# Row maxima through a line in DRAM that accumulating DMAs add to the logits, with a new order of loads and steps

## The diff under test

The maxima are negated on VectorE, written by a GpSimd DMA as one line of 512 numbers to DRAM, and four GpSimd DMAs of 1 MB add that line, broadcast over partitions and blocks, to LT. The products with ones, the diagonals, the copy and the four VectorE subtractions are gone. The own batch is loaded in two halves, the qkv weights come on the same queue behind it, and phi's quarters and the other batches then alternate. The copy of the first transposed tokens on ScalarE is in two halves. The plan's order is new, with the steps maxB and sub still in its text: maxB now marks the place of the DMAs on GpSimd, and sub marks nothing.

```diff
 PLAN_TEXT = """
-    warm0 stats0 norm0 wq phi0 xT0 phi1 warm1 phi2 qkv0 L0 stats1 stats2 norm1 qkv1 norm2 qkv2 stats3 phi3 L1
-    qkv3 rmsA xT1 L2 xT2 rmsB rmsC split0 L3 L4 split1 values D0 D1 norm3 D2 stackT0 stats4 stats5 stackT1 L5
-    stackT2 stackT3 L6 xT3 warm2 norm4 A0 norm5 A1 L7 D3 stats6 A2 A3 pv0 xT4 D4 A4 stats7 A5 pv1 D5 A6 A7 pv2
-    norm6 D6 xT5 A8 norm7 A9 pv3 yT0 D7 D8 max1 xT6 A10 A11 max2 pv4 D9 D10 xT7 pv5 A12 A13 D11 D12 max3 pv6 A14
-    A15 max4 D13 D14 D15 A16 max5 A17 max6 own pv7 D16 D17 yT1 D18 D19 squares Y0 A18 max7 A19 pv8 Y1 disp0 D20
-    D21 D22 D23 maxT disp1 D24 D25 maxB low0 pv9 A20 A21 D26 D27 low1 D28 D29 sub0 disp2 slots0 A22 A23 low2 D30
-    D31 D32 D33 A24 A25 pv10 pv11 y0 disp3 D34 low3 D35 comb0 D36 D37 D38 D39 D40 D41 disp4 A26 A27 slots1 D42
-    yT2 sub1 D43 D44 pv12 A28 A29 low4 Y2 D45 D46 pv13 A30 sub2 A31 pv14 y1 pv15 disp5 D47 sub3 D48 D49 yT3 D50
-    comb1 low5 D51 Y3 D52 fin D53 slots2 D54 D55 comb2 tail y2 C0 C1 disp6 C2 low6 AOT disp7 C3 low7 slots3 C4
-    y3 C5 proj comb3 C6 out C7
+    stats0 norm0 wq xT0 stats1 phi0 warm0 warm1 qkv0 phi1 qkv1 norm1 warm2 qkv2 qkv3 phi2 stats2 rmsA norm2 L0
+    L1 L2 rmsB rmsC xT1 values split0 phi3 L3 L4 L5 xT2 L6 split1 D0 stackT0 stats3 stackT1 D1 warm3 stackT2
+    stats4 stackT3 norm3 stats5 D2 A0 warm4 xT3 norm4 A1 A2 D3 L7 A3 norm5 pv0 A4 A5 xT4 stats6 D4 A6 pv1 pv2 A7
+    norm6 A8 xT5 D5 stats7 D6 A9 A10 pv3 A11 xT6 D7 norm7 yT0 D8 D9 D10 xT7 A12 A13 pv4 D11 max1 D12 D13 D14
+    disp0 D15 low0 D16 D17 pv5 pv6 max2 A14 own A15 D18 D19 D20 disp1 D21 D22 D23 squares Y0 D24 max3 pv7 A16
+    low1 A17 D25 D26 disp2 D27 A18 A19 max4 slots0 D28 D29 yT1 D30 D31 max5 D32 D33 D34 max6 D35 pv8 A20 sub0
+    A21 A22 pv9 max7 y0 A23 A24 pv10 disp3 D36 D37 maxT D38 low2 pv11 A25 A26 Y1 low3 D39 disp4 D40 D41 D42
+    slots1 sub1 yT2 A27 A28 pv12 y1 A29 pv13 A30 A31 disp5 low4 maxB D43 D44 D45 pv14 pv15 yT3 sub2 low5 Y2 D46
+    comb0 D47 D48 Y3 D49 D50 D51 disp6 fin slots2 D52 D53 AOT D54 D55 comb1 comb2 proj sub3 tail low6 C0 C1
+    disp7 y2 C2 comb3 low7 C3 slots3 C4 y3 out C5 C6 C7
 """
...
-BANK_WORK = [s for s in PLAN if s[0] in ("xT", "qkv", "stackT", "Y", "slots", "y", "maxT", "maxB", "AOT", "proj")]
+BANK_WORK = [s for s in PLAN if s[0] in ("xT", "qkv", "stackT", "Y", "slots", "y", "maxT", "AOT", "proj")]
...
+        max_line = nc.dram_tensor("max_line", (TT, P), F32, kind="Internal").ap()
...
-            sp.dma_start(x[:], x_own.rearrange("(p t) c -> p t c", t=TT)).then_inc(x_in, 16)
-            for c in range(CH):
-                sp.dma_start(phi_raw[:, c * CW:(c + 1) * CW], phi[:, c * CW:(c + 1) * CW]).then_inc(phi_in[c], 16)
-            for j in range(OTHERS):
-                sp.dma_start(x_stage[:, j], x_rest[j].rearrange("(p t) c -> p t c", t=TT)).then_inc(rest_in[j], 16)
+            for pair in range(2):
+                ts = slice(2 * pair, 2 * pair + 2)
+                sp.dma_start(x[:, ts], x_own.rearrange("(p t) c -> p t c", t=TT)[:, ts]).then_inc(x_in[pair], 16)
+            sp.dma_start(wq_raw, wq_t).then_inc(wq_in, 16)
+            for k in range(OTHERS):
+                if k < CH:
+                    sp.dma_start(phi_raw[:, k * CW:(k + 1) * CW], phi[:, k * CW:(k + 1) * CW]).then_inc(phi_in[k], 16)
+                sp.dma_start(x_stage[:, k], x_rest[k].rearrange("(p t) c -> p t c", t=TT)).then_inc(rest_in[k], 16)
...
-                pe.wait_ge(xTh_out, 1)
+                pe.wait_ge(half_out if t < TT // 2 else xTh_out, 1)
...
-            def maxima_to_all(step):
-                dst = bank_slot(step)
-                pe.wait_ge(consts, 3)
-                pe.wait_ge(diag_out, TT)
-                for t in range(TT):
-                    last = nc.tensor.matmul(dst[:, t * P:(t + 1) * P], ones[:], diag[:, t, :], start=True, stop=True)
-                last.then_inc(bank_filled, 1)
...
-                copy(xT_h[:, step[1], :], bank_at(k)[:]).then_inc(xTh_out, 1)
+                if step[1] == 0:
+                    copy(xT_h[:, 0, 0:NT // 2], bank_at(k)[:, 0:NT // 2]).then_inc(half_out, 1)
+                    copy(xT_h[:, 0, NT // 2:NT], bank_at(k)[:, NT // 2:NT]).then_inc(xTh_out, 1)
+                else:
+                    copy(xT_h[:, step[1], :], bank_at(k)[:]).then_inc(xTh_out, 1)
...
             def combine_weights(c):
-                act.wait_ge(shift_out, c + 1)
+                act.wait_ge(shift_in[c], 16)
...
-            act.dma_start(wq_raw, wq_t).then_inc(wq_in, 16)
...
-                dve.wait_ge(ident_out, 2)
-                for t in range(TT):
-                    nc.vector.tensor_scalar(diag[:, t, :], ident[:], row_max[:, t:t + 1], None, ALU.mult).then_inc(diag_out, 1)
-
-            def maxima_copy(step):
-                src = bank_full(step)
-                nc.vector.tensor_copy(max_all, src).then_inc(bank_read, 1)
-
-            def subtract_max(c):
-                read_done(dve, ("maxB", 0))
-                part = LT[:, c * SUB:(c + 1) * SUB, :]
-                nc.vector.tensor_tensor(part, part, max_all.unsqueeze(1).to_broadcast([P, SUB, NT]), ALU.subtract).then_inc(shift_out, 1)
+                nc.vector.tensor_scalar(row_max[:], row_max[:], -1.0, None, ALU.mult).then_inc(rmax_out, 1)
...
+            def subtract_max():
+                gp.wait_ge(rmax_out, 1)
+                nc.gpsimd.dma_start(max_line.rearrange("t p -> p t"), row_max[:], allow_slow_non_contiguous=True).then_inc(line_out, 16)
+                gp.wait_ge(line_out, 16)
+                line = max_line.rearrange("t p -> (t p)").unsqueeze(0).unsqueeze(0).to_broadcast([P, SUB, NT])
+                for c in range(CH):
+                    nc.gpsimd.dma_start(LT[:, c * SUB:(c + 1) * SUB, :], line, accum_op=ALU.add).then_inc(shift_in[c], 16)
```

More of the change, by code:

```diff
@@ L141, in program @@
         disp_l = nc.alloc_sbuf_tensor_at("disp_l", [P, 2, TT, CW], F32R, offset=at_acc)
-        ident, ident16, ones = sb("ident", [P, P]), sb("ident16", [P, P], F16), sb("ones", [P, P])
+        ident, ident16 = sb("ident", [P, P]), sb("ident16", [P, P], F16)
         x = sb("x", [P, TT, C])
@@ L168, in program @@
         inv_Z = sb("inv_Z", [P, TT])
+        max_line = nc.dram_tensor("max_line", (TT, P), F32, kind="Internal").ap()
         AO = work[:, 0]
         AOT = dx[:, 0].rearrange("p t c -> p (t c)")
-        diag = top[:, 1].rearrange("p (t m) -> p t m", t=TT)
-        max_all = top[:, 0]
         xn_h, xn_l = xn_split[:, 0], xn_split[:, 1]
@@ L185, in program @@
         pvb = ctx.enter_context(nc.psum_tensor("pvb", [P, 512], F32))
-        x_in, wq_in, wp_in, bias_in = sem("x_in"), sem("wq_in"), sem("wp_in"), sem("bias_in")
+        x_in = [sem("x_in0"), sem("x_in1")]
+        wq_in, wp_in, bias_in = sem("wq_in"), sem("wp_in"), sem("bias_in")
         phi_in = [sem(f"phi_in{c}") for c in range(CH)]
@@ L191, in program @@
         W_in = [sem(f"W_in{c}") for c in range(CH)]
-        stored = sem("stored")
+        stored, line_out = sem("stored"), sem("line_out")
         ring_filled, bank_filled, pv_done, comb_done = sem("ring_filled"), sem("bank_filled"), sem("pv_done"), sem("comb_done")
-        ring_read, xTh_out, phih_out, yT_out = sem("ring_read"), sem("xTh_out"), sem("phih_out"), sem("yT_out")
+        ring_read, half_out, xTh_out, phih_out, yT_out = sem("ring_read"), sem("half_out"), sem("xTh_out"), sem("phih_out"), sem("yT_out")
         bank_read_act = sem("bank_read_act")
@@ L203, in program @@
         squared_out, lnms_out, guess_out = sem("squared_out"), sem("lnms_out"), sem("guess_out")
-        sum_out, top_out, rmax_out, diag_out = sem("sum_out"), sem("top_out"), sem("rmax_out"), sem("diag_out")
+        sum_out, top_out, rmax_out = sem("sum_out"), sem("top_out"), sem("rmax_out")
         vv_out, fin_out, invZ_out, total_out = sem("vv_out"), sem("fin_out"), sem("invZ_out"), sem("total_out")
@@ L209, in program @@
         scaled = sem("scaled")
-        V_out, vsq_out, shift_out = sem("V_out"), sem("vsq_out"), sem("shift_out")
+        V_out, vsq_out = sem("V_out"), sem("vsq_out")
+        shift_in = [sem(f"shift_in{c}") for c in range(CH)]
         V_in = qkv[:, :, 2 * C:3 * C].rearrange("p t (h d) -> p t h d", h=H)
@@ L437, in combine @@
                 if i == 0:
-                    pe.wait_ge(consts, 4)
+                    pe.wait_ge(consts, 3)
                     pe.wait_ge(yT_out, NHG)
@@ L478, in _ @@
                     maxima_T(step)
-                if name == "maxB":
-                    maxima_to_all(step)
                 if name == "AOT":
@@ L517, in values @@
                 read_done(act, ("qkv", TT - 1))
-                act.wait_ge(consts, 5)
+                act.wait_ge(consts, 4)
                 copy(V_v, V_in).then_inc(V_out, 1)
@@ L528, in rms_guess @@
                 act.wait_ge(rms_out, 1)
-                act.wait_ge(consts, 6)
+                act.wait_ge(consts, 5)
```

(7 more changed lines are left out.)

## The program it belongs to

```python
x = L0_attn_x                                  # 8 x 512 x 128, float32
xn = _layernorm(x, axis=-1)
x = x + _L0_attn_ref(xn, w_qkv, w_proj) + _L0_ffn_ref(xn, phi, W, b)

# attention, 16 heads of 8 channels
qkv = (x @ w_qkv.T).reshape(B, N, 3, H, D)
q, k = _rms_norm(q), _rms_norm(k)
attn = softmax(einsum('bhnd,bhmd->bhnm', q, k) * scale, axis=-1)
y = einsum('bhnm,bhmd->bhnd', attn, v)
Vn = v / maximum(norm(v, axis=-1, keepdims=True), NORM_EPS)
y = y - sum(y * Vn, axis=-1, keepdims=True) * Vn
out = y.transpose(0, 2, 1, 3).reshape(B, N, C) @ w_proj.T

# soft mixture of experts, 64 experts of 32 slots
logits = einsum('bmd,dnp->bmnp', x, phi)
dispatch = softmax(logits, axis=0)             # over the 8 batches
combine = softmax(logits.reshape(bsz, m, n * p), axis=-1)   # over 2048 slots
slots = einsum('bmd,bmnp->bnpd', x, dispatch)
y = einsum('bnpd,nde->bnpe', slots, W) + b[None, :, None, :]
out = einsum('bnpd,bmnp->bmd', y, combine)
```

## The kernel as it stood

| | before |
|---|---|
| median of 3 runs (lowest, highest) | 171.92 us (171.32, 195.76) |
| the profiled execution's own time | 172.57 us |
| its span on the slowest core | 170.8 us |
| granted TensorE clock | 1.00 |
| busy PE, DVE, ACT, POOL | 162.7, 148.6, 133.2, 15.5 us |
| DMA | 9.10 MB, 5294 packets |

### One profiled run, no edit

One profiled execution on the slowest core, in us unless ns is written; L12 is line 12 of the kernel. 1 busy time (PEld: TensorE's weight loads), 2 busy tenths in 40 slices (PEclk: granted clock), 3 DMA queues, 4 the chain that ended last, 5 costly groups with the idle time before them and its releaser, 6 DMA issues.

```text
span 170.8 us, 2895 instructions; the slowest of 8 cores (168.9 to 170.8 us)
## 1 busy us (share of the span) xinstructions
PE 162.7 (95%) x1046; PEld 121.3 (71%) x1046; DVE 148.6 (87%) x259; ACT 133.2 (78%) x146; POOL 15.5 (9%) x24
## 2 busy tenths in 40 slices
PE   6994899999999999999999999999999999999993
PEld 6973787755466655868768757778564888899893
DVE  0848999999999899999999999999899999997224
ACT  3178489999999899999988979989999694795000
POOL 4334140223500000000000000000000000000000
DMA  5999920000006700000000003300001500000002
GB/s 144 227 252 204 162 61 0 0 0 4 2 0 205 286 4 2 0 0 0 4 0 0 0 4 115 130 0 2 4 0 27 219 4 0 2 4 0 0 4 61
DMA packets 5294, 9.10 MB, mean 53 GB/s; under 512 B 416, under 2 KB 3232, under 8 KB 4768
## 3 DMA queue, kind: packets, MB, share of 16 engines
q1 hardware_dynamic: 5136, 8.72, 18.7%
q10 hardware_dynamic: 144, 0.20, 0.3%
HBM read 8.65 MB, written 0.26 MB: 52 GB/s over the span
## 4 chain that ended last, share of the span: by engine, by line
PE 82%; DMA 6%; ACT 4%; DVE 4%; SPq 1%; issue 1%
PE ring L259 16%; PE ring L261 15%; PE ring L260 15%; PE pvb L367 9%; DMA W_sb<-x_rest 6%; PE ring L445 5%; PE ring L353 3%; PE pvb L445 2%; PE bank L386 2%; ACT stackT L491 2%; PE bank L388 2%; PE bank L387 2%; PE bank L399 2%; PE bank L294 1%; PE ring L316 1%; PE bank L377 1%
## 5 line engine op out<-in xcount | busy, mean ns | idle before, releaser
L557 ACT ACTIVATE E<-ring 128x1024 f32<-128x1024 f32 x56 | 56.5, 1030 | 9.6 <-PE ring L261 9.0
L731 DVE SCALAR_TENSOR_TENSOR acc<-E,acc 128x1024 f32<-128x1024 f32 x48 | 58.2, 1220 | 2.4 <-ACT E L557 0.4
L259 PE MATMUL ring<-phi_h,xT_h 128*128 128x512 f32 x112 | 45.5, 406 | 0.0
L261 PE MATMUL ring<-phi_h,xT_l 128*128 128x512 f32 x112 | 43.8, 391 | 0.0
L260 PE MATMUL ring<-phi_l,xT_h 128*128 128x512 f32 x112 | 43.7, 390 | 0.0
L550 ACT ACTIVATE probs<-ring 128x1024 f32<-128x1024 f32 x32 | 31.1, 1032 | 2.0 <-PE ring L353 1.7
L259 PEld LDWEIGHTS ring<-phi_h,xT_h 128*128 128x128 f32 x112 | 21.0, 188 | 10.5 <-ACT E L557 4.8
L261 PEld LDWEIGHTS ring<-phi_h,xT_l 128*128 128x128 f32 x112 | 21.0, 188 | 4.6
L260 PEld LDWEIGHTS ring<-phi_l,xT_h 128*128 128x128 f32 x112 | 21.1, 188 | 3.9
L367 PE MATMUL pvb<-probs,V 128*32 128x512 f32 x128 | 16.8, 604 | 0.2 <-ACT probs L550 0.2
L445 PE MATMUL ring<-y,LT 128*128 128x129 f32 x96 | 13.2, 275 | 0.0
(11 more groups left out here) (130 smaller groups left out, 218.5 us busy)
## 6 DMA issues: line engine op xcount, KB each, us to landing
W_sb<-W SPq DMA_DIRECT2D x4, 1024.0 KB, 5.9
W_sb<-x_rest SPq DMA_DIRECT2D x7, 256.0 KB, 10.9
acc<-phi SPq DMA_DIRECT2D x4, 256.0 KB, 6.2
y<-b SPq DMA_DIRECT2D x4, 256.0 KB, 9.5
x<-x_own SPq DMA_DIRECT2D x1, 256.0 KB, 3.8
out<-x SPq DMA_DIRECT2D x4, 64.0 KB, 1.6
work<-wq_t ACTq DMA_DIRECT2D x1, 192.0 KB, 3.9
wp<-wp_t SPq DMA_DIRECT2D x1, 64.0 KB, 11.0
```

The lines of the kernel that those rows point to most:

```text
L259: nc.tensor.matmul(dst, st_h, mv_h, start=True, stop=False)
L261: return nc.tensor.matmul(dst, st_l, mv_h, start=False, stop=True)
L557: nc.scalar.activation(E[:, d % E_RING, :], src, ACT.Exp).then_inc(ring_read, 1)
L731: nc.vector.scalar_tensor_tensor(out=dst, in0=E[:, d % E_RING, :], scalar=MOST, in1=dst, op0=ALU.min, op1=ALU.add).then_inc(sum_out, 1)
```

## Forecast, written ahead of the run

The prediction took TensorE to bound the kernel where the change acts, leading 82% of the chain of waits. Its terms summed as 171.9 - 2.8 - 0.9 - 0.7 + 0.3 = 167.8 us, range 165.0 to 173.0 us.

## On the chip

Change in run time: +18.5%.

The changed kernel takes 204.2 us as the median of 4 runs (203.7 to 204.4), against 171.8 us for the kernel before on the same chip. The ratio is 1.185, with a 95% interval of 1.180 to 1.191: 32 us slower. Runs in which one die showed a lower granted clock (here one of the kernel before, 195.76 us) are left out of the ratios, and of the times of the kernel before that are given with the experiments. The profiled execution took 204.19 us.

What follows compares the result with a forecast made beforehand.

Steps and rivals of the forecast that it cites:

- at the likelier pace they are hidden: Four added 1 MB DMAs: 47 us if each also reads its destination, against some 45 us of TensorE work after the maxima.
- a late first exponential would stop ScalarE and soon TensorE: Combine exponentials: ScalarE reaches the first in its fixed order, so a late one stops both engines; no term in the sum.
- The other side: Accumulating DMAs slower than twice the weights' pace or starting late; combine products wait some 10 us, about 178 us; slower: 0.14.
- VectorE's relief: VectorE's four subtractions, 9.1 us, do not appear in the chain of waits; removing them shortens nothing by itself.
- The wait for the first other batch: TensorE's 3.1 us wait for that batch's differences should nearly vanish, queued behind one phi quarter, not four: -2.8 us.
- the sum of terms: Whole kernel, from 171.9 us: -2.8 first other batch, -0.9 broadcast, -0.7 stack copies, +0.3 transfers and split copy.
- The 0.7 us: From 27 to 34 us: the new order spreads ScalarE's stack copies, and VectorE may take more sums late: -0.7 us.
- the other terms: TensorE's broadcast of the maxima goes: -0.9 us; more and smaller transfers and the split copy at the start: +0.3 us.

## Review

### Why the prediction was wrong

The prediction was 167.8 us, 2% faster. Measured were 204.2 us against 171.8, 32 us slower.

**The main cause** is the transfers that apply the maxima, and two properties of them that have nothing to do with how many bytes they move. All 2048 pieces read one and the same 2 KB of DRAM, which takes 14.2 us for each 1 MB; and that line is first written in 512 pieces of 4 bytes, after which DMA traffic crawls for much of the time until about 129 us, some 20 us after the write is issued. With rows of their own for the adds the kernel took 181.6 us, with the line written in one piece 183.0 us, with both 170.5 us, a ratio of 0.987 to the kernel before on the same chip. So the two together are the whole loss of 32 us, and they also hid a gain of about 2 us. They don't simply add: either alone gives back over 21 us, since the start of a late, slow train of transfers and its length push the same end. Why the chip is slow at either of them isn't shown.

**The failed step** is the one that read "at the likelier pace they are hidden". It took the weight load's 5.9 us for 1 MB, or twice that, 11.8 us, if each transfer must also read what it adds to. That made 24 or 47 us for the four, against 45 us of TensorE work, of which only the first is hidden. Measured were 76.6 us from their first issue to their last landing. Two parts of the step were wrong.

- The price. Both paces were priced by bytes, and neither the add nor the bytes is what costs. With plain writes in place of the adds the kernel took 205.7 us, at 14.4 us for 1 MB; with adds from rows of their own 1 MB took 5.4 us, close to the lower of the two paces, and with plain writes of such rows 4.2 us. The add costs 1.2 us for 1 MB, and the shared source some 9 us more. Collectives: The Full Stack, in the Trainium skill, says under why ReduceScatter is half of AllGather that a reducing transfer is slow for its second source read and not for the sum, by a measured factor of 1.93. By that rule 1 MB would take, as an estimate, twice the 4.2 us; the runs here show 1.3 times for an SBUF destination (1.5 times by the landings), and the measurement decides.
- The start. The step counted bytes and left out when the first byte moves. That a late first exponential would stop ScalarE and soon TensorE was said in words, and stood in the sum with nothing. The line was issued at 107.3 us, and the first of the four landed at 151.2 us, 44 us later. In the kernel with both causes removed the four exponentials came at 130.6, 146.5, about 148.3 and 152.1 us, that is 23, 39, 41 and 45 us after the line. The 45 us was right for the last exponential only; the first has 23 us, and it stands early in ScalarE's fixed order, ahead of difference steps that TensorE's ring waits for. It alone stopped ScalarE for 18.8 us and every engine for over 10.

**The other side was named and under-priced.** The prediction gave accumulating DMAs that run slower than twice the weights' pace, or start late behind the scattered write, as the way to a slower kernel, at 178 us, with a chance of 0.14 for anything slower by over 2%. Both happened, but the transfers weren't slow because they accumulate: plain writes of the same line were as slow. It allowed one wait of 10 us at the end, and there were three, of 18.8, 9.5 and 9.4 us. The wait in the middle also lowered TensorE's granted clock to 0.50: the twelve difference products behind it, 0.43 us apart and not 0.23, cost some 2.4 us more.

**What is right.** TensorE bounds the kernel without these waits: it leads 85% of the chain in the kernel with both causes removed. VectorE's relief is real, 148.6 to 141.4 us busy, and none of the old kernel's chain hung on it. That it is worth nothing in the new order isn't shown: with the old way of the maxima put back into the new plan the kernel took 182.5 us, but at places that made TensorE wait at once, 2.7 and 3.6 us. The wait for the first other batch, 3.1 us, is gone: TensorE is busy for 9.6 of the 10 us from 10 to 20 us, against 6.9 before. But the sum of terms was -4.1 us, and the same plan with the DMAs out of the way gained only 1.3%, with an interval of 0.3 to 2.3% (0.5 to 4 us). The end of ScalarE's 81st read of the ring tells the same before any of the waits: 121.2 us in the changed kernel against 123.6, so 2.4 us ahead. The 0.7 us that the prediction expected from spreading ScalarE's stack copies, from 27 to 34 us, didn't come: from 20 to 30 us TensorE was busy for 8.8 us against 9.8, a loss of 1.0. How much each of the other terms gave was not tried apart.

**A rival for the late start** was that GpSimd, which prepares these transfers, was held up by VectorE. SBUF — State Buffer, in the Trainium skill, describes that in its box on the "DVE blocks DMA" trap: while VectorE runs an operation in a two-port mode, GpSimd can't write the descriptors of its DMA. The runs don't bear it out as the cause: with the line in one piece and nothing else changed GpSimd issued its first add 2.1 us after the line, beside the same VectorE work, where the changed kernel took 9.8 us.

### What to carry to other kernels

Price a transfer by its source and its pieces, not by its bytes alone: a broadcast that reads one short line of DRAM thousands of times moved here at between a quarter and two fifths of the pace of own rows, whether it wrote or added, and 2 KB written in 4-byte pieces held things up for longer (9 to 20 us) than 1 MB loaded in 8 KB pieces took to land (6 us). When work moves from an engine to a DMA, write down for each consumer when it first asks, in its engine's fixed order, and compare that with when the first part lands, not the total with the total. And to tell what makes a DMA slow, change one property at a time, its operation, its source, its pieces, and leave queue, bytes and place alone.

### What was not expected of the hardware

- Reads of one 2 KB line of DRAM for 128 partitions, 16 pieces each: 471 ns for a packet of 2 KB, 14 us for 1 MB, with the DMA engines busy all the time; rows of their own: 198 ns and 5.4 us. Whether it is the address, the number of readers, or that 8 cores do so at once, was not tried.
- 512 writes of 4 bytes to DRAM: the records show 16 packets of 128 bytes, 116 to 182 ns each in the changed kernel, against 11 ns with the line in one piece. They end 2 us after the issue, at 109.3 us, but GpSimd's wait for them ends at 117 to 129 us in the four kernels that have them, and others' transfers crawl until about 129 us. The fourth load of expert weights, issued at 119.8 us, landed 28.3 us later; with the line in one piece it took 15.6 us, beside adds as slow, and with own rows too 11.0 us. In the table of specifications of DMA: Bandwidth & Descriptors, the Trainium skill says that transfers below 512 bytes are done as read-modify-write; no record here shows such reads. Its section on back-pressure in remote DMA says that stalled writes stall the other queues of their engine too. It speaks of transfers between cores, but the 8 KB instruction loads of 3.3 to 3.8 us, on another queue, look like that; where the writes stood in the meantime stays open.
- The add in a DMA is cheap: 1.2 us for 1 MB into SBUF, or 1.9 us by the landings.
